# Attention stage: where sums and statistics of the late tiles run, and the order of scores and products on TensorE

**Profile.** The page is one execution under the profiler, slowest core; times in us unless marked ns, Lnnn a source line. Parts: engine busy times, 40 slices in busy tenths (PEclk is TensorE's granted clock), DMA queues, the critical chain, the costliest instruction groups (busy, mean ns, idle before and its releaser), DMA issues.

```text
span 665.4 us, 14931 instructions
## 1 busy us (share of the span) xinstructions
PE 473.9 (71%) x4930; PEld 370.9 (56%) x4930; DVE 411.8 (62%) x1150; ACT 368.3 (55%) x787; POOL 331.1 (50%) x339
## 2 busy tenths in 40 slices
PE   4999521117385667046899999893599999998944
PEld 1345510012154545034787787641499999998944
DVE  4396778899221111269999999988834444443456
ACT  1578566609131113024877777622188898887833
POOL 3000000000568787546688888702375777777750
PEclk9899555558596777655999999976589999999987
DMA  8011459300154445360000000054521111111129
GB/s 280 2 34 50 97 177 309 150 0 0 39 158 107 102 105 94 50 231 1 2 2 4 2 2 4 2 136 90 179 53 40 53 53 50 53 53 54 53 86 334
DMA packets 40328, 54.79 MB, mean 82 GB/s; under 512 B 10240, under 2 KB 30784, under 8 KB 39872
## 3 DMA queue, kind: packets, MB, share of 16 engines
q1 hardware_dynamic: 29584, 40.51, 19.2%
q0 software_dynamic: 10240, 13.12, 9.0%
q10 hardware_dynamic: 432, 0.23, 0.1%
HBM read 34.40 MB, written 19.43 MB: 81 GB/s over the span
## 4 chain that ended last, share of the span: by engine, by line
PE 31%; POOL 23%; issue 15%; DVE 13%; ACT 8%; DMA 8%; SPq 1%; DVEq 0%; POOLq 0%; ACTq 0%
POOL arena L587 6%; PE psum L1517 5%; PE psum L1805 5%; PE psum L1489 5%; PE psum L1811 4%; PE psum L1821 4%; POOL results L618 3%; POOL scratch L533 3%; ACT arena_b L1311 3%; POOL v_x L577 2%; PE psum L1642 2%; DMA results<-extra,dest_i 2%; POOL x_tok L570 2%; ACT arena_b L1309 2%; POOL x_tok L594 2%
## 5 line engine op out<-in xcount | busy, mean ns | idle before, releaser
L533 POOL DMA_INDIRECT scratch<-table,idx x32 | 31.4, 982 | 174.6 <-DVE idx L880 165.2
L609 POOL DMA_INDIRECT arena<-normed,gather_i x64 | 62.1, 970 | 43.7 <-DVE gather_i L1142 22.2
L1188 DVE SCALAR_TENSOR_TENSOR extra<-scratch,owned,extra 128x128 f32 x71 | 25.2, 355 | 80.5 <-ACT scratch L1454 36.4
L618 POOL DMA_INDIRECT results<-extra,dest_i x64 | 63.4, 991 | 21.4 <-issue 9.1
L587 POOL TENSOR_TENSOR arena<-arena,peak 128x1024 f32<-128x1024 f32 x32 | 60.9, 1904 | 25.4 <-DVE peak L992 25.4
L1430 ACT COPY arena_b<-w_sb 128x768 f32 x71 | 58.6, 825 | 19.2 <-issue 19.2
L1489 PE MATMUL psum<-cst,arena 128*128 128x128 f32 x320 | 52.5, 280 | 12.9 <-DMA arena<-normed,gather_i 10.9
L1805 PE MATMUL psum<-scratch,arena_b 128*128 x426 | 61.1, 280 | 0.6 <-ACT scratch L1419 0.6
L1340 ACT ACTIVATE arena_b<-psum,bu_sb 128x512 f32<-128x512 f32 (+1 forms) x24 | 16.5, 686 | 80.3 <-PE psum L1632 80.3
L1811 PE MATMUL psum<-scratch,arena_b 128*128 x426 | 59.8, 277 | 0.0
L1821 PE MATMUL psum<-arena 128*128 128x128 f32 x426 | 58.9, 275 | 0.0
(11 more groups left out here) (268 smaller groups left out, 1209.8 us busy)
## 6 DMA issues: line engine op xcount, KB each, us to landing
arena<-in_w_down_dram SPq DMA_DIRECT2D x8, 768.0 KB, 4.6
w_sb<-in_w_dram SPq DMA_DIRECT2D x3, 1536.0 KB, 11.1
table<-extra SPq DMA_DIRECT2D x8, 256.0 KB, 2.3
y_even<-x_tok SPq DMA_DIRECT2D x16, 128.0 KB
y_odd<-zeros SPq DMA_DIRECT2D x4, 512.0 KB
normed<-extra SPq DMA_DIRECT2D x8, 256.0 KB, 2.3
x_image<-x_tok SPq DMA_DIRECT2D x16, 128.0 KB
x_tok<-x_image SPq DMA_DIRECT2D x1, 2048.0 KB, 7.8
```

Of the source, the lines that this page charges most:

```text
L533: nc.gpsimd.indirect_dma_start(out=rows_b[:, e // 4 % 4, e % 4, :], out_offset=None, in_=table[:, :], in_offset=bass.IndirectOffsetOnAxis( ...
L609: nc.gpsimd.indirect_dma_start(out=rows_d[:, t % ROWS_D, :], out_offset=None, in_=normed[:, :], in_offset=bass.IndirectOffsetOnAxis(ap=gat ...
L618: nc.gpsimd.indirect_dma_start(out=results[:, :], out_offset=bass.IndirectOffsetOnAxis(ap=dest_i[:, t:t + 1], axis=0), in_=y_ring[:, t % R ...
```

**Old kernel.**

| what | value |
|---|---|
| time of the runs | 667.37 us median of 3 (662.09 to 742.6) |
| profiled execution: its span | 665.4 us |
| TensorE matmul busy | 473.9 us, 71% |
| VectorE busy | 411.8 us, 62% |
| ScalarE busy | 368.3 us, 55% |
| GpSimd busy | 331.1 us, 50% |
| chain that ended last | PE 31%, POOL 23%, issue 15%, DVE 13%, ACT 8%, DMA 8% |

**Reference program.**

```python
x = x + conv(layernorm(x)); t = tokens(x)
t = t + experts_by_choice(layernorm(t)); x = image(t)
# the stage that is changed: window attention
part = windows(layernorm(x))                       # 128 windows of 64 tokens, 128 channels
qkv = part @ qkv_w.T + qkv_b
attn = einsum('whid,whjd->whij', q * scale, k) + bias + mask      # 16 heads of 8
x = x + einsum('whij,whjd->whid', softmax(attn), v)
t = t + top2_experts(layernorm(t))
```

**Patch.** The sums of tiles 8 to 11 go to VectorE, those of tiles 12 to 19 stay on GpSimd ahead of its loop, and those of tiles 20 to 31 move into steps 5 to 7 of GpSimd's loop. The statistics of tiles 8 to 31 become one chunk: VectorE takes them in steps 4 to 7, six tiles each, with one variance, one root in ScalarE's step 7, and one scale at the start of VectorE's step 8. On TensorE scores is called first in each step, ahead of products and both transposes.

```diff
@@ -37,7 +37,9 @@
 HEADS, HDIM, WIN = 16, 8, 64
 SCALE = HDIM ** -0.5
 CHUNKS_C = [(0, 4), (4, 8), (8, 20), (20, 32)]
+STATS_C = [(0, 4), (4, 8), (8, 32)]
 SUM_TILES = 2
+DVE_SUM_END = 12
 EXPERTS_D, FF_D = 8, 384
 GATE_ROWS = 32
 CHUNKS_D = FF_D // P
@@ -404,6 +406,7 @@
          c_pe, c_av, c_o, c_res, c_va, c_vb, c_rs) = (sem(f"c_{s}") for s in (
              "sum", "rel", "one", "xn", "tr", "xt", "qkv", "q", "k", "v", "s", "sb", "mx", "sub", "exp",
              "pt", "pe", "av", "o", "res", "va", "vb", "rs"))
+        c_pair, PAIRS_FROM = s_pad, 1
         (d_xn, d_tr, d_xt, d_log, d_dm, d_ex, d_sel, d_pre, d_map, d_inv, d_idx) = (
             sem(f"d_{s}") for s in ("xn", "tr", "xt", "log", "dm", "ex", "sel", "pre", "map", "inv", "idx"))
         d_col, d_digit, d_word = (sem(f"d_{s}") for s in ("col", "digit", "word"))
@@ -554,14 +557,23 @@
                 if e + 4 * LAG < EXPERTS_B:
                     fetch(e + 4 * LAG)
 
-            for c in range(2, len(CHUNKS_C)):
-                first, end = CHUNKS_C[c]
-                pool.wait_ge(ld_x[c], 16 * 3)
-                pool.wait_ge(c_sum, c)
+            def sum_pairs(first, end):
+
                 for t in range(first, end, SUM_TILES):
                     tiles = slice(t, t + SUM_TILES)
-                    ins = nc.gpsimd.tensor_tensor(x_tok[:, tiles, :], x_tok[:, tiles, :], extra[:, tiles, :], ALU.add)
-                ins.then_inc(c_sum, 1)
+                    nc.gpsimd.tensor_tensor(x_tok[:, tiles, :], x_tok[:, tiles, :], extra[:, tiles, :],
+                                            ALU.add).then_inc(c_pair, 1)
+
+            pool.wait_ge(ld_x[2], 16 * 3)
+            sum_pairs(DVE_SUM_END, CHUNKS_C[2][1])
+
+            def late_sums(t):
+
+                if t == 5:
+                    pool.wait_ge(ld_x[3], 16 * 3)
+                if 5 <= t <= 7:
+                    at = CHUNKS_C[3][0] + 4 * (t - 5)
+                    sum_pairs(at, at + 4)
 
             def value_bias(t):
 
@@ -593,7 +605,7 @@
                 xs = x_tok[:, t:t + 1, :]
                 nc.gpsimd.tensor_tensor(xs, xs, att[:, t % 2:t % 2 + 1, :], ALU.add).then_inc(c_res, 1)
 
-            short_pipeline(TILES, [(residual, 8), (values, 6), (minus_peak, 4), (value_bias, 1)])
+            short_pipeline(TILES, [(residual, 8), (values, 6), (minus_peak, 4), (value_bias, 1), (late_sums, 0)])
 
             pool.wait_ge(d_tab, 16 * BLOCKS)
             pool.wait_ge(d_tr, BLOCKS)
@@ -928,12 +940,18 @@
             dve.wait_ge(c_rel, 3)
 
             def chunk(c):
-                return slice(*CHUNKS_C[c])
+                return slice(*STATS_C[c])
+
+            def sum_on_dve(tiles):
+                nc.vector.tensor_tensor(x_tok[:, tiles, :], x_tok[:, tiles, :], extra[:, tiles, :],
+                                        ALU.add).then_inc(c_sum, 1)
+
+            def pairs_before(tile):
+                return PAIRS_FROM + (tile - DVE_SUM_END) // SUM_TILES
 
             def chunk_sum(c):
                 dve.wait_ge(ld_x[c], 16 * 3)
-                nc.vector.tensor_tensor(x_tok[:, chunk(c), :], x_tok[:, chunk(c), :], extra[:, chunk(c), :],
-                                        ALU.add).then_inc(c_sum, 1)
+                sum_on_dve(chunk(c))
 
             def chunk_variance(c):
                 dve.wait_ge(c_sum, c + 1)
@@ -945,6 +963,12 @@
                 inverse_root(chunk(c), c_sqrt, c + 1)
                 nc.vector.scalar_tensor_tensor(recentre[:, chunk(c)], mean[:, chunk(c)], -1.0, rstd[:, chunk(c)],
                                                ALU.mult, ALU.mult).then_inc(c_rs, 1)
+
+            def late_stats(first, end):
+                if first < DVE_SUM_END:
+                    dve.wait_ge(c_sum, 3)
+                dve.wait_ge(c_pair, pairs_before(end))
+                stats_of(slice(first, end))
 
             def later_chunks(t):
 
@@ -954,13 +978,22 @@
                 if t == 1:
                     chunk_scale(1)
                 if t == 3:
-                    chunk_variance(2)
+                    dve.wait_ge(ld_x[2], 16 * 3)
+                    sum_on_dve(slice(CHUNKS_C[2][0], DVE_SUM_END))
                 if t == 4:
+                    late_stats(8, 14)
+                if t == 5:
+                    late_stats(14, 20)
+                if t == 6:
+                    late_stats(20, 26)
+                if t == 7:
+                    late_stats(26, TILES)
+                    variance(chunk(2), c_var, 1e-6)
+
+            def late_scale(t):
+
+                if t == 8:
                     chunk_scale(2)
-                if t == 6:
-                    chunk_variance(3)
-                if t == 7:
-                    chunk_scale(3)
 
             chunk_sum(0)
             chunk_variance(0)
@@ -1029,7 +1062,7 @@
                 if t >= TILES - NORMS_HIDDEN:
                     norm_block(t - (TILES - NORMS_HIDDEN))
 
-            short_pipeline(TILES, [(normalize, 8), (add_bias, 4), (find_peak, 4), (keys, 2), (later_chunks, 0),
+            short_pipeline(TILES, [(late_scale, 0), (normalize, 8), (add_bias, 4), (find_peak, 4), (keys, 2), (later_chunks, 0),
                                    (early_variance, 5), (tile_stats, 9), (early_norm, 8)])
 
 
@@ -1238,12 +1271,14 @@
 
             def chunk_root(c):
                 act.wait_ge(c_var, c + 1)
-                tiles = slice(*CHUNKS_C[c])
+                tiles = slice(*STATS_C[c])
                 nc.scalar.activation(std[:, tiles], var_eps[:, tiles], ACT.Sqrt).then_inc(c_sqrt, 1)
 
             def later_roots(t):
-                if t in (1, 4, 7):
-                    chunk_root((1, 4, 7).index(t) + 1)
+                if t == 1:
+                    chunk_root(1)
+                if t == 7:
+                    chunk_root(2)
 
 
             def block_root(n, var_ready, sqrt_done):
@@ -1345,7 +1380,7 @@
             act.wait_ge(c_rel, 1)
 
             def norm_tile(t):
-                for c, (first, _) in enumerate(CHUNKS_C):
+                for c, (first, _) in enumerate(STATS_C):
                     if t == first:
                         act.wait_ge(c_rs, c + 1)
                 if t > 1:
@@ -1744,7 +1779,7 @@
                 if t >= TILES - 2:
                     gate_block(t - (TILES - 2))
 
-            short_pipeline(TILES, [(products, 2), (transpose_normed, 1), (transpose_prob, 6), (scores, 3),
+            short_pipeline(TILES, [(scores, 3), (products, 2), (transpose_normed, 1), (transpose_prob, 6),
                                    (weigh_values, 7), (early_gate, 7)])
 
 
```

**Effect.** Slower: a run takes 17.6% more time than it did.

The changed kernel takes 785.29 us (median of 5 runs, 780.99 to 786.7) against 667.41 us: a ratio of 1.176, 95% interval 1.1706 to 1.1817. It is 118 us slower, 53 us above the upper end of the range.

What follows compares the result with a forecast made beforehand. VectorE was taken to bound the steady steps, at 3.85 us each. With 36 us from a new loop in some 25 steps and net about 9 us in the head, 45 us on 667 gave 712 us, range 697 to 732.

Steps and rivals of the forecast that it cites:

- Scores first closes a loop: Steady steps: TensorE's scores wait for add_bias, products behind them, keys need the copies; 1.45 us more in each step.
- the predicted loop: Steady steps: add_bias, scores, products, ScalarE's copies, keys, next add_bias; 0.17, 0.69, 1.64, about 0.1 and 2.68, 5.3 us together.
- A fall of the granted clock in TensorE's new gaps: TensorE's new gaps: a lower granted clock would push the time towards 745 us; no chance of its own given.
- its 45 us: Whole kernel: 36 us from the steady steps and net about 9 us from the head, on 667 us.
- The head: First steps up to add_bias of tile 4: an earlier start gains, slower looped steps lose; net about 9 us slower.
- Both halves: Head: scores of tile 1 move from 302.83 to about 299; from there to add_bias of tile 4, 18.2 becomes 31.5 us.
- a wait of VectorE for GpSimd's sums in each step: Head, four steps to add_bias of tile 4: this wait, statistics and slow matrix work make about 31.5 us; no separate size.
- the prediction had 36: Steady steps: 1.45 us more in each of some 25 steps, 36 us, all on the path.

Runs made afterwards that it cites:

- three spare products: The changed kernel with normalize called behind find_peak and three unread matrix products at the end of each TensorE step: 713.26 us, a step of 5.30 us.

**Why the prediction had the sign and missed the size.**

The main cause: scores (queries times keys), called first in TensorE's step, have to wait until VectorE's add_bias has read the scores of the tile before out of their banks, and everything behind them on TensorE waits too. The last call of TensorE's step is weigh_values (probabilities times values); VectorE's normalize waits for its result and stands ahead of add_bias, so the two engines run one after the other. A step went from 3.84 to 7.95 us: 1.96 us of this is the serial loop itself, 2.15 us the low granted clock that came with TensorE's gap in it. With the order put back alone the kernel took 672.7 us instead of 785.3; with the order alone changed in the old kernel it took 789.7, beside 669.7 for the old kernel.

Point by point:

- **Scores first closes a loop, 1.45 us in each step.** That there is a loop through add_bias, scores and TensorE's step was right, and it lies on the path. The prediction took it to run through products, ScalarE's copies and keys (VectorE's read of the new products), 5.3 us long, with normalize as 0.5 us of plain work on the way. That step failed. Normalize waits for weigh_values, the last call of TensorE's step, so the loop runs through all of TensorE. With spare products added that keep the clock at 1.00 it takes 5.80 us, 1.96 over before, not 1.45. VectorE's wait for weigh_values is 0.61 us of it; without that wait it would be 5.2 us, by an estimate from these two numbers, so the predicted loop was nearly the right length, but it was not the longest. With normalize moved behind VectorE's find_peak the kernel took 718.5 us, with a mean step of 5.18. That is no second measure of the 5.3: normalize is no longer in that loop, its clock was a mean of 0.82, and its last wait is for ScalarE's exponentials.
- **"A fall of the granted clock in TensorE's new gaps", left outside the range.** This is the larger part of the miss. The prediction named it, put it at about 33 us (towards 745) without a sum, and left it out of its 45 us. TensorE, which was 99% busy or more in the steady stretch before, at a clock of 1.00, now idles 1.9 us in each step and gets a mean of 0.64. Scores take 1.12 to 1.16 us instead of 0.69, and in a serial loop every such microsecond counts: 7.95 less 5.80 is 2.15 us a step. Filling the gap with spare products brought the clock to 1.00 and the time from 785.3 to 732.6 us.
- **The head, the first steps of the loop, about 9 us.** Its size held: from the first transpose of a normed tile to add_bias of tile 4 it takes 41.80 us instead of 32.75, 9.05 more. Both halves came out: scores of tile 1 start 4.1 us earlier in this stretch, and from there to add_bias of tile 4 it takes 31.3 us (31.5 were forecast). One of the terms did not: a wait of VectorE for GpSimd's sums in each step. There was one, of 0.55 us, while 2.1 us of waits of add_bias for ScalarE's exponentials (0.66 and 1.42) are not named in it (before, one such wait of 0.78). So close a figure is luck in part. With the order put back 2.1 of the 9.05 stay, so the larger part is the order's.
- **The end of the loop** was not in the sum. From tile 29 to tile 31 it takes 13.27 us instead of 7.38.

The sum closes: 9.05 in the head, 25 steps of 4.11 or 102.8, and 5.9 at the end are 117.8 us. From the first transpose of a normed tile to the end of the execution the two traces differ by 118.3 (377.1 and 495.4 us). Their whole spans, 665.4 and 779.1, differ by 113.7 only, as the stage started 4.6 us earlier in the one after; in the traces of the kernels with these sums and statistics it starts anywhere from 283.7 to 290.1 us, so this is not the change. Of the 102.8 the prediction had 36. Some 13 more are the longer loop (25 times 0.51), and 54 are the clock (25 times 2.15).

In the trace after, the clock swings within the steps: it is 0.50 while scores run behind the gap (461.2 to 462.4 us), 1.00 in one weigh_values (1.11 us, from 458.2) and 0.50 in the next (1.90 us, from 466.2). The Trainium skill, page "TensorE: Matmul & The Clock Gate", section "A second HAM failure mode: psum-queue depth-cycling", tells of a kernel in which TensorE goes idle briefly and often between groups of products, so that its clock swings between the half and the full rate. This case agrees: its clock moves between these two levels, with a mean of 0.64.

The changes to sums and statistics, which were the longer part of the diff, are worth little: 1.0% slower, 0.65 to 1.39, when they are alone. In a trace of the kernel with the order put back that is 5.9 us up to tile 7. Of these, 2.1 lie ahead of tile 4, where VectorE waits 2.45 and 3.13 us for sums that GpSimd now makes in its loop. The other 3.8 lie between tile 4 and tile 7, where VectorE waits 2.29 and 1.73 us for weigh_values at a clock of 0.69, while the old kernel is at 1.00 there; why the clock rises later was not shown. Under the new order they are no loss: from the first transpose to add_bias of tile 4 it takes 45.1 us with the order alone, 41.8 with both changes.

**What to carry to other kernels.**

In a software pipeline in which each engine runs its calls in order, a call that waits for the other engine's newest result belongs behind the calls that do not need that result: put first, it holds up everything that could have run in the meantime. When you look for the loop that an order closes, follow every wait of the other engine back to the last call of the step, not only the one that you noticed; the longest loop sets the step. And when a change leaves TensorE with a short gap in every step, price the loop at the low clock as well, and put that price inside the range.

**What the runs showed of the hardware.**

With a gap of 1.9 us in each step of 7.3 to 8.8 us TensorE's granted clock stayed at a mean of 0.64 through 180 us. Four products that nobody reads, 2.0 us a step, filled the gap, brought the clock to 1.00 for 120 us on end and made the kernel 52.7 us faster. Where the serial loop was cut by moving normalize, the clock rose to a mean of 0.82 from 340 to 460 us without any filling, TensorE being busy 109 of these 120 us, and the step was then no longer than with three spare products at 1.00 (5.18 against 5.30 us). That does not make the low clock free there: 0.42 of the 5.30 us is the delay by the spare products.
